# Steps of a rolled pipeline loop written out, and two of ScalarE's conversions moved into the step in front

### Which function is being tuned?

```python
h = jnp.maximum(_layernorm(x, axis=-1), 0.0)
x = x + _L0_gnn_ref(h, adj, L0_gnn_weight, L0_gnn_bias, L0_gnn_node_w, L0_gnn_edge_w)
h = jnp.maximum(_layernorm(x, axis=-1), 0.0)
x = x + _L1_gnn_ref(h, adj, L1_gnn_W)

# L0: attention over the edges
node_att = jax.nn.softmax(x @ node_w, axis=0)
h = x @ edge_w
e = jnp.where(adj > 0, h @ h.T, NEG_BIG)
output = adj * (node_att * jax.nn.softmax(e, axis=1)) @ (x @ weight) + bias
# L1: a Moebius product with W and a weighted midpoint over the same edges
```

### What was edited?

`staged` loses its loop: steps 3 to 6 are written out like the others, on ScalarE, POOL, TensorE and VectorE. On ScalarE the last step of the front stage converts units 0 to 3 of group 1 instead of 0 and 1. In the pipeline, units 0 and 1 of the next group move ahead of the aggregates of blocks 2 and 3, and units 2 and 3 of the next group take the place that units 0 and 1 had, between the four exponentials and L701. A step then starts its own conversions with unit 4.

```diff
-        def staged(eng, body, begun=0, rolled=True, beside=None):
-            def step(n):
+        def staged(eng, body, begun=0, beside=None):
+            for n in range(begun, NG + 3):
                 stage = lambda d: (n - d, (n - d) % 2) if 0 <= n - d < NG else None
                 body(stage(0), stage(1), stage(2), stage(3))
                 if beside:
                     beside(n)
-            if not rolled:
-                for n in range(begun, NG + 3):
-                    step(n)
-                return
-            for n in range(begun, 3):
-                step(n)
-            with eng.Fori(0, (NG - 3) // 2) as j:
-                for k in (0, 1):
-                    g = 2 * j + k
-                    body((g + 3, 1 - k), (g + 2, k), (g + 1, 1 - k), (g, k))
-            for n in range(3 + (NG - 3) // 2 * 2, NG + 3):
-                step(n)
...
                 if n == NG + 2:
-                    unit_conv(a, 1, 1, 0)
-                    unit_conv(a, 1, 1, 1)
+                    for u in range(HALVES):
+                        unit_conv(a, 1, 1, u)
...
-                for u in range(2, UNITS * GB):
+                for u in range(HALVES, UNITS * GB):
                     conv(u, wd)
+                conv(0, ahead)
+                conv(1, ahead)
                 for b in (2, 3):
                     aggregate(b)
...
-                conv(0, ahead)
-                conv(1, ahead)
+                conv(2, ahead)
+                conv(3, ahead)
                 if at_:
                     a.wait_ge(L["less"], g + 1)
```

More of the change, by code:

```diff
@@ L1965, in first @@
                     a.drain().then_inc(s_mid, 1)
-            staged(a, first, rolled=False, beside=early_act(a))
+            staged(a, first, beside=early_act(a))
             fast_act(a)
@@ L1990, in _ @@
             t.wait_ge(s_eet, 2)
-            staged(t, front_pe(f0, rhs_g, DY)(t), rolled=False, beside=early_pe(t))
+            staged(t, front_pe(f0, rhs_g, DY)(t), beside=early_pe(t))
             t.wait_ge(s_hi, NB)
@@ L2040, in first @@
                     d.drain().then_inc(s_eet, 1)
-            staged(d, first, rolled=False, beside=early_dve(d))
+            staged(d, first, beside=early_dve(d))
             fast_dve(d)
```

### What did one profiled run look like?

One profiled execution on the slowest core, in us unless ns is written; L12 is line 12 of the kernel. 1 busy time (PEld: TensorE's weight loads), 2 busy tenths in 40 slices (PEclk: granted clock), 3 DMA queues, 4 the chain that ended last, 5 costly groups with the idle time before them and its releaser, 6 DMA issues.

```text
span 724.0 us, 12785 instructions
## 1 busy us (share of the span) xinstructions
PE 495.6 (68%) x3804; PEld 413.5 (57%) x3804; DVE 471.4 (65%) x1977; ACT 350.2 (48%) x718; POOL 396.6 (55%) x458
## 2 busy tenths in 40 slices
PE   3588463949698596988867877895266674757660
PEld 2367342738587485977766766784155553545440
DVE  3476757886877578686878578685444254476744
ACT  3596663655573555647340556477121121244553
POOL 4043537375655663566566610066477777777740
PEclk9798865959989899898989999998599798998885
DMA  8954579887879657786532400004433333335621
GB/s 310 394 204 173 189 283 366 291 314 254 291 232 369 219 219 266 244 342 211 185 94 67 101 17 1 1 1 148 147 97 99 103 100 97 97 106 159 193 75 59
DMA packets 38161, 128.92 MB, mean 178 GB/s; under 512 B 6224, under 2 KB 23504, under 8 KB 34000
## 3 DMA queue, kind: packets, MB, share of 16 engines
q1 hardware_dynamic: 22736, 84.87, 31.2%
q0 software_dynamic: 15360, 43.29, 21.3%
HBM read 115.49 MB, written 12.65 MB: 177 GB/s over the span
## 4 chain that ended last, share of the span: by engine, by line
PE 25%; DVE 25%; issue 13%; POOL 12%; ACT 9%; DMA 8%; DVEq 6%; ACTq 1%; POOLq 0%; SPq 0%
POOL work L1497 12%; PE bank L826 8%; DMA work<-in_adj 5%; PE bank L765 3%; ACT work L622 3%; DVE fs L1060 3%; PE bank L1589 2%; DVEq L1215 2%; PE bank L253 2%; PE bank L1768 2%; PE bank L797 2%; DMA table_h<-front 2%; DVE work L1104 1%; ACT L1211 1%; PE bank L810 1%
## 5 line engine op out<-in xcount | busy, mean ns | idle before, releaser
L720 POOL DMA_INDIRECT work<-table_h,work x160 | 161.4, 1009 | 99.6 <-issue 71.6
L1497 POOL DMA_INDIRECT work<-table_y,idx x128 | 130.7, 1021 | 39.0 <-issue 38.7
L622 ACT ACTIVATE work<-work 128x2048 bf16<-128x2048 f32 x64 | 121.6, 1902 | 45.6 <-DMA work<-in_adj 30.2
L826 PE MATMUL bank<-work 128*128 128x128 f32 x640 | 98.9, 318 | 15.7 <-DVEq L1106 15.7
L826 PEld LDWEIGHTS bank<-work 128*128 128x128 f32 x640 | 92.5, 230 | 17.5 <-DVEq L1106 15.0
L1589 PE MATMUL bank<-work 128*128 128x257 f32 x256 | 74.5, 442 | 19.8 <-DMA work<-table_y,idx 19.8
L765 PE MATMUL bank<-work 128*128 128x256 bf16 x512 | 70.8, 292 | 12.8 <-ACT work L622 12.8
L1589 PEld LDWEIGHTS bank<-work 128*128 128x128 f32 x256 | 55.4, 222 | 35.6 <-DMA work<-table_y,idx 26.4
L1585 PE MATMUL bank<-work 128*128 128x257 f32 x128 | 40.1, 440 | 48.9 <-ACT work L1600 40.5
L1362 DVE SCALAR_TENSOR_TENSOR fs<-work 128x256 f32<-128x256 f32 x32 | 13.7, 427 | 84.6 <-ACTq L1617 84.2
L765 PEld LDWEIGHTS bank<-work 128*128 128x128 bf16 x512 | 51.8, 104 | 27.3 <-ACT work L622 17.2
(11 more groups left out here) (271 smaller groups left out, 1006.6 us busy)
## 6 DMA issues: line engine op xcount, KB each, us to landing
work<-in_adj SPq DMA_DIRECT2D x32, 2048.0 KB, 9.7
table_y<-work SPq DMA_DIRECT2D x8, 520.0 KB, 3.7
gx<-in_x SPq DMA_DIRECT2D x8, 512.0 KB, 8.5
table_h<-front SPq DMA_DIRECT2D x8, 512.0 KB, 4.7
front<-in_x POOLq DMA_DIRECT2D x8, 512.0 KB, 5.0
out<-gx SPq DMA_DIRECT2D x8, 512.0 KB, 3.4
work<-table_h,work POOLq DMA_INDIRECT x160, 6.1
work<-table_y,idx POOLq DMA_INDIRECT x128, 2.8
```

The costliest lines, as they stand in the source:

```text
L622: a.activation(abf[:, u % HALVES, :], adu[:, b % 2, h, :], ACT.Copy, accum_out=cnt[:, k, b, h:h + 1]).then_inc(L["conv"], 1)
L720: p.indirect_dma_start(gat[:, k, n, :], None, table_h, bass.IndirectOffsetOnAxis(ix[:, k, n:n + 1], 0)) \
L826: last = t.matmul(bank[4 + b % 2][:, c * P:(c + 1) * P], gat[:, k, n, c * P:(c + 1) * P], otp[:, n, :], start=(q == 0), stop=(q == TILES - 1))
L1497: p.indirect_dma_start(gtm[:, n % OCT, q, :], None, table_y, bass.IndirectOffsetOnAxis(idx[:, n * TILES + q:n * TILES + q + 1], 0)) \
```

### How fast was the old version?

| what | value |
|---|---|
| three runs | 718.46, 720.37, 721.83 us |
| profiled execution | 725.74 us, its span 724.0 us |
| mean granted TensorE clock | 0.861 |
| busy in the span: TensorE, VectorE, ScalarE, POOL | 495.6, 471.4, 350.2, 396.6 us |
| pipeline steps 1 to 10 in the span | about 84 to 455 us |

### What did the forecast say?

VectorE was taken as the bound nearly by itself within steps 2 to 7. Gains of 5.7 (loop), 2.1 (keys) and 3.6 us (step 1) sum to 11.4, from 720.37 to 709.0 us; range 704.5 to 715.5 us.

### Did it help?

New time over old: 0.9902, so faster.

The changed kernel is **faster, by about 1%: its time stands to that of the kernel before as 0.9902, 95% interval 0.9875 to 0.9928**. The medians of 19 runs of each are 717.14 and 722.45 us; they take in executions more than 1.5% longer than the fastest of their kernel, which every ratio here leaves out (5 of these 19 after, and 4 of 6 in the first of the runs with added matmuls at the turn). On the 720.37 us of the forecast the ratio makes 713.3 us, a gain of 7.1 us (5.2 to 9.0). I forecast 709.0 us, a gain of 11.4, with a range of 704.5 to 715.5. The sign, the range and the mechanism of the largest term held; the sum was too large by some 4 us.

A forecast was written before the change was run, and what follows sets the result against it.

The forecast's parts named there:

- The loop, 5.7 us: Jump back into step 5: writing the loop out removes VectorE's 6.84 us idle; 5.7 us gained, 6.6 at most.
- rival D: Steps 3 to 6: written-out fresh code starves VectorE; with one stall in each step 731.8 us, slower; chance 0.06.
- Rival B: Start of step 5: VectorE's stall is not due to the jump and stays; 714.7 us; chance 0.06.
- idle put to issue over 1 us: Sign that the prediction is wrong: such idle, of more than 1 us, standing inside steps 3 to 6.
- The keys of blocks 2 and 3, 2.1 us: Steps 4, 5 and 7: earlier conversions remove VectorE's waits for packs 6 and 7; 2.1 us gained (0 to 2.3).
- What is given up elsewhere: nothing: Full steps and behind: moved conversions' loads land in time for aggregates and L701; no cost, 0 us.
- rival C: Steps 3 to 6: late loads hold up the aggregates of blocks 2 and 3 by 8.8 us; 717.8 us; chance 0.08.
- Step 1, 3.6 us: Step 1: keys start 4.8 us earlier, step 2's first copy 1.2 us late; 3.6 us gained (1.5 to 4.8).
- rival A: Step 1 gives its lead back as new units wait before step 2's first copy; costs 3.6 us, 712.6 us; chance 0.20.
- One sign: Sign for the profile after: ScalarE never waits for in_adj, the load, ahead of the units 6.
- The order of ScalarE, 5.7 of the 11.4 us: ScalarE's earlier conversions: gains of 2.1 us at the keys of blocks 2 and 3 and 3.6 us in step 1.

The follow-up runs named there:

- the two pairs: Two profiled executions each of the kernel before and the changed kernel, unaltered; up to the last L1093 the changed one gained 9.40 and 8.79 us.

### Why was the prediction right or wrong?

**The loop, 5.7 us: right.** Step 5 lost 5.8 and 6.6 us in the two pairs, and the run with the loop written out alone gained 6.7 us (4.5 to 8.8, of its ratio's interval on 724 us). Fresh straight code shows no stall of VectorE: L1005 carries no bracket in any of the steps 3 to 7, and no wait of VectorE in steps 3 to 6 that is put to issue is longer than 0.21 us, so rival D falls. The Trainium skill's remark that going on into the next piece of straight code is mostly hidden ("Runtime: NRT & Kernel Launch", "Instruction fetch mechanics") agrees with that. Rival B falls as well.

My sign against myself, "idle put to issue over 1 us" inside these steps, was drawn too wide: taken by its words it came true on other engines. TensorE's 1.48 to 1.51 us and POOL's 2.65 us stood in the kernel before as well (1.51 to 1.56, 2.78 to 3.18). ScalarE's is new, 2.05 to 4.45 us ahead of unit 0 of the next group, in step 4:

```profile
223.00 1.91 ACT L609 ACTIVATE work<-work 128x2048 bf16<-128x2048 f32 x1 [4.45 <-issue]
```

It cost nothing there, since ScalarE then still waited for TensorE's aggregates (below); which of the things that unit waits for came last, the profile does not show.

**The keys of blocks 2 and 3, 2.1 us: this is the step that failed.** The rows went as I wrote: none of L910's second rows in steps 2 to 7 carries a bracket. But steps 3, 4, 6 and 7 gained 1.18 and -0.03 us where 1.74 was due, and the written-out kernel with the old order, which keeps a wait of 0.92 us, is no slower in steps 3 to 7 (204.5 against 205.7 us). The premise was wrong: "Within steps 2 to 7 VectorE is therefore the bound nearly by itself." I left out the waits at the turn of the step, for L690 at its end and ahead of the masks behind it (2.30 to 2.66 us in the steps 3, 4, 6 and 7 of before), because they looked like a part of the step and not like waits that grow when another one goes. What grew in the changed kernel is the wait for L690, by 0.83, 0.87 and 0.89 us in steps 3, 4 and 6, 2.6 us in sum; the wait ahead of the masks did not, it fell to 1.76 to 2.59 us. In step 4 it was 1.35 us less ahead of the keys, 0.87 more for L690 and 0.09 less ahead of the masks (the rows below, before and after), which leaves 0.57, and the step became 0.38 us shorter; step 6, which had no wait ahead of the keys to lose, became 0.65 us longer:

```profile
207.53 0.17 DVE L1034 TENSOR_TENSOR work<-work,bank 128x10 f32<-128x10 f32 x1 [2.30 <-PE bank L849]
```

```profile
205.29 0.17 DVE L1023 TENSOR_TENSOR work<-work,bank 128x10 f32<-128x10 f32 x1 [2.21 <-PE bank L838]
```

The masks' wait, behind TensorE's turn at 1.2 GHz, stands next: when the run with unit 2 moved took the wait for L690 away, it was the one that grew (0.87 us off, 0.87 us on in step 4 to 5). VectorE's own busy time in steps 3, 4, 6 and 7 grew as well, from 126.4 to 127.3 us in the first pair and from 126.2 to 126.7 in the second; why is open.

**"What is given up elsewhere: nothing": wrong in its place.** I looked for loads that land late in front of the aggregates (rival C). Those did not hold anything up: in steps 3 to 6 ScalarE stood 3.17 to 5.93 us waiting for TensorE ahead of block 2's aggregate, and no unit behind it waited for a load. What came late were the aggregates themselves: 6.34 us for 40 instead of 4.71, at the lower clock. Why the clock fell is open; an idle time of 1.66 us in front of them came with both clocks. With the two units behind them VectorE waits 0.83 to 0.89 us longer for L690 in four steps, 3.5 us in sum. I first took that for the whole shortfall; the run without that wait was no faster, so it is not, by itself, a price. Step 7 has no units ahead of L690 (there is no next group), and it did become shorter, 41.50 to 40.09 us.

**Step 1, 3.6 us: half.** By the starts it is 1.84 us in both pairs; counted from the pipeline's first L1016 and L1005, which came 0.56 and 0.54 us later after, it is 2.4. VectorE's keys came 4.3 us earlier in the first pair and 2.1 in the second (4.8 forecast), and step 2's first copy waited for its load about as I had worked out: unit 2 stood 3.39 us waiting for it, and the copy came near 118 us in the first pair. (The middle of my 115.3 to 119.8 us lies 1.05 us behind 116.5, not 1.2; that changes nothing.) One sign did not hold: unit 6 of step 1 still waited 1.62 us for its load, to 100.33 us, which my own sum allowed (97.9 to 101.4). So rival A, the lead given back, holds for a part of it. On the way through step 2 of the first pair another 1.5 us went; there POOL's additions of x ran at the same time as by_slot's small instructions, which took 0.50 to 0.71 us instead of some 0.2. That they are the cause was not tried.

**The range** held because it reached up to A and B; that what came is close to A's 712.6 us is chance, since only part of what A took off was lost in step 1, and the keys' term, which A kept, came to little. The order of ScalarE, 5.7 of the 11.4 us, is worth 2.5 us (-0.3 to 5.4) in the rolled loop, and beside the written-out loop no more than the intervals hide.

### What carries over to other kernels?

A wait that is taken away from the engine that seems to be the bound is worth its length only if that engine waits nowhere else in the same period: add up all its waits in a step, small ones too, and ask of each what ends it and whether it will grow. And an engine that is made to finish early is idle at a new place; look up the granted clock of TensorE's work behind each such place (here it was 0.5 in some profiles and 1.0 in others behind the same 1.7 us). Where TensorE waits in front of work on the path, a few matmuls that nothing reads may be the cheapest gain, and the place counts: 14 a step ahead of the sums by slot gave nothing (0.991), 22 a step at the turn were worth some 4 to 7 us beside the change's own 7, and with unit 2 moved the kernel ran at 0.976 and 0.981 of the kernel before, ahead of the changed one.

### What was not expected of the hardware?

- The granted clock stood at 0.5 at the turn into each of the steps 3 to 8, before and after, with idle times of TensorE of 1.4 to 2.8 us there; 6 + 16 added matmuls of 256 columns brought it to 0.88 to 1.0 in the two profiles read.
- 40 aggregates took 6.34 us at a clock of 0.5 for a part of them and 4.71 us at 1.0, and 1.66 to 2.0 us of idle ahead of the sums by slot came with either (0.5 in step 4 of the changed kernel, 1.0 in steps 3, 4, 5 and 7 with unit 2 moved). With 6 + 16 matmuls at the turn and the changed kernel's order, the aggregates of three of the steps 3 to 6 still ran at 0.5.
- VectorE's wait at the loop's jump back was 6.84, 7.53 and 6.32 us in three profiles; in straight code the same instruction waited 0.29 us at most.
